# Reordering ScalarE's second exponentials, the transposed attention weights and the output projection in a fused decoder layer

**Profile.** One profiled execution on the slowest core, in us unless ns is written; L12 is line 12 of the kernel. 1 busy time (PEld: TensorE's weight loads), 2 busy tenths in 40 slices (PEclk: granted clock), 3 DMA queues, 4 the chain that ended last, 5 costly groups with the idle time before them and its releaser, 6 DMA issues.

```text
span 4570.3 us, 168690 instructions
## 1 busy us (share of the span) xinstructions
PE 4091.5 (90%) x67616; PEld 3495.5 (76%) x67616; DVE 3349.4 (73%) x9272; ACT 2816.9 (62%) x7622; POOL 2084.0 (46%) x2135
## 2 busy tenths in 40 slices
PE   6988989889898898988989898898988989889896
PEld 5877868778687776877778787787877868778685
DVE  5777677776777777777777876778777687777774
ACT  5666666656566565665666656566665666656664
POOL 3625435254452543535345353453635436354360
PEclk8999989999899998999999888998989989999898
DMA  3011020110201111010110201102011020110200
GB/s 123 6 57 46 31 72 13 57 38 31 73 13 57 37 40 64 13 66 28 40 64 13 74 20 39 64 13 74 20 46 58 13 77 17 48 55 22 68 6 22
DMA packets 40222, 196.56 MB, mean 43 GB/s; under 512 B 5744, under 2 KB 16256, under 8 KB 18816
## 3 DMA queue, kind: packets, MB, share of 16 engines
q1 hardware_dynamic: 39424, 185.50, 12.0%
HBM read 181.29 MB, written 4.19 MB: 41 GB/s over the span
## 4 chain that ended last, share of the span: by engine, by line
PE 70%; issue 11%; POOL 7%; ACT 7%; DVE 4%; SPq 0%; POOLq 0%; DMA 0%; DVEq 0%; ACTq 0%
PE bank L899 15%; PE bank L1076 6%; PE bank L1084 5%; PE bank L983 5%; PE bank L1123 5%; PE bank L1017 4%; PE bank L1105 3%; PE bank L1115 3%; PE bank L935 2%; ACT state_all L547 2%; PE bank L926 2%; PE bank L1096 2%; PE bank L1056 2%; PE bank L1028 2%; PE bank L1059 2%
## 5 line engine op out<-in xcount | busy, mean ns | idle before, releaser
L899 PE MATMUL bank<-xT,w_part 128*128 128x256 f32 x4096 | 1000.0, 402 | 6.5 <-DVE co L1462 3.7
L899 PEld LDWEIGHTS bank<-xT,w_part 128*128 128x128 f32 x4096 | 814.6, 202 | 162.2 <-issue 34.4
L1462 DVE SCALAR_TENSOR_TENSOR co<-bank,conv_w,co 128x253 f32<-128x253 f32 (+2 forms) x2016 | 799.4, 473 | 142.8 <-ACT co L529 142.8
L342 POOL TENSOR_TENSOR state_all<-state_all 128x512 f32<-128x512 f32 x112 | 141.9, 1267 | 963.7 <-ACT state_all L547 963.7
L529 ACT ACTIVATE co<-bank,conv_w 128x256 f32<-128x256 f32 x896 | 369.7, 479 | 253.7 <-PE bank L899 253.4
L614 ACT ACTIVATE desk<-bank 96x256 f16<-96x256 f32 x512 | 193.1, 377 | 343.1 <-PE bank L1017 340.9
L1545 DVE STREAM_TRANSPOSE desk<-desk 96x256 f16<-96x256 f16 x512 | 223.3, 436 | 159.9 <-ACT desk L614 152.5
L410 POOL TENSOR_TENSOR r_and_v<-space,c_ones 32x256 f32<-32x256 f32 x384 | 276.7, 721 | 120.8 <-PE bank L1076 92.7
L1017 PE MATMUL bank<-desk 32*32 32x64 f16 (+1 forms) x15360 | 267.0, 187 | 59.6 <-POOL desk L375 22.4
L380 POOL TENSOR_TENSOR space<-c_eye_b,space 96x256 f32<-96x256 f32 x128 | 92.8, 725 | 484.5 <-DVE space L1553 484.5
L1017 PEld LDWEIGHTS bank<-desk 32*32 32x32 f16 x15360 | 191.8, 93 | 143.8 <-issue 111.4
(11 more groups left out here) (247 smaller groups left out, 10204.7 us busy)
## 6 DMA issues: line engine op xcount, KB each, us to landing
w_part<-in_w_parts SPq DMA_DIRECT2D x160, 1024.0 KB, 4.9
xT<-in_xT SPq DMA_DIRECT2D x16, 256.0 KB, 5.0
x_tok<-in_x SPq DMA_DIRECT2D x16, 256.0 KB, 2.7
out_x<-x SPq DMA_DIRECT2D x16, 256.0 KB, 2.8
ctx_sb<-in_ctx SPq DMA_DIRECT2D x16, 77.0 KB
w_o<-in_w_o SPq DMA_DIRECT2D x1, 1024.0 KB, 4.9
xwq<-in_xwq SPq DMA_DIRECT2D x1, 512.0 KB, 6.1
xwk<-in_xwk SPq DMA_DIRECT2D x1, 512.0 KB, 6.2
```

The lines of the kernel that those rows point to most:

```text
L899: ins = MM(bank[GATE_BANKS[q] if n == EARLY else 4 + q][:, T * j:T * j + T], w_part[e][:, k, o:o + DH], xT[:, k, :], start=(k == 0), stop= ...
L1462: v.scalar_tensor_tensor(o, src[:, j, 0:T - late_by], conv_w[:, tile, k:k + 1], o, ALU.mult, ALU.add).then_inc(s["tap_v"], 1)
```

**Timings so far.**

| | before |
|---|---|
| median of 3 runs | 4577.61 us (4566.8 to 4597.56) |
| profiled execution, time | 4572.15 us |
| profiled execution, span | 4570.3 us |
| TensorE (PE) busy | 4091.5 us, 90% |
| VectorE (DVE) busy | 3349.4 us, 73% |
| ScalarE (ACT) busy | 2816.9 us, 62% |
| GpSimd (POOL) busy | 2084.0 us, 46% |
| mean granted TensorE clock | 0.913 of full speed |

**Reference program.**

```python
def delta_net(x):                        # x (16, 256, 256); 8 heads, 3 key/value pairs a token
    q, k, v = conv_silu(x @ Wq), conv_silu(x @ Wk), conv_silu(x @ Wv)   # causal, 4 taps
    beta = 2 * sigmoid(x @ Wb); g = -exp(A_log) * softplus(x @ Wa + dt_bias)
    q, k = l2norm(q) / sqrt(128), l2norm(k)
    for t in tokens:
        S = S * exp(g[t])
        for i in range(3):
            S = S + beta[t, i] * outer(k[t, i], v[t, i] - k[t, i] @ S)
        o[t] = q[t] @ S
    o = o * rsqrt(mean(o * o) + 1e-5) * rms_weight * silu(x @ Wg)
    return o @ Wo

def cross_attention(x, ctx):             # ctx (16, 77, 256); 16 heads of 16
    qk = heads(x @ Wq.T + bq) @ heads(ctx @ Wk.T + bk).T
    feats = [mean(qk / 4), mean(max(qk / 4)), mean(var(softmax(qk / 4)))]     # per head
    t = exp(clip(w3 @ gelu(w2 @ gelu(w1 @ feats + b1) + b2) + b3, log 0.1, log 10))
    return (softmax(qk / (2 * t)) @ heads(ctx @ Wv.T + bv)) @ Wo.T + bo

def ffn(x):
    h = x @ W1 + b1
    h = h + (cos(theta) * w_re + sin(theta) * w_im) * w_im * sin(theta + 0.1 * h) * 0.1
    return relu(h) @ W2 + b2

x = layernorm(x + delta_net(x))
x = layernorm(x + cross_attention(x, ctx))
x = layernorm(x + ffn(x))
```

**Change tried.** Three orders change; no instruction is added or left out. On ScalarE, the two exponentials of the final attention weights (`tail_weights`) go ahead of the decays' exponentials. The eight groups of transposes of the weights on TensorE and their evacuations on ScalarE are split four and four around part 4. On TensorE, the output projection of the first 128 tokens is cut: heads 0 to 2 in the step before the last, head 3 ahead of the last step's `outputs`, heads 4 to 7 behind it; the two banks of part 0 go one before and one behind `outputs_turned`, and the context's transposes move behind the projection of the second 128 tokens.

```diff
--- before.py
+++ after.py
@@ -767,8 +767,8 @@
                     act.wait_ge(s["d2_v"], 2 * b + t + 1)
                     A(ex[:, half(t), :], qk[:, half(t), :], ACT.Exp).then_inc(s["e2_a"], 1)
 
-            def tail_turned(b):
-                for q in range(8):
+            def tail_turned(b, quarters):
+                for q in quarters:
                     act.wait_ge(s["eT_ps"], 8 * b + q + 1)
                     A(exT[q // XG][:, XG * (q % XG):XG * (q % XG) + XG, :].rearrange("k r q -> k (r q)"), bank[q % 4][0:SK, :], ACT.Copy).then_inc(s["eT_a"], 1)
 
@@ -818,7 +818,7 @@
                     tail_scores(b)
                     tail_net(b)
                     tail_weights(b)
-                    tail_turned(b)
+                    tail_turned(b, range(8))
                     tail_values(b)
                     tail_x2(b)
                     tail_ffn(b)
@@ -829,11 +829,12 @@
                 part(b + 1, 1)
                 tail_scores(b)
                 part(b + 1, 2, late=lambda: tail_net(b))
+                tail_weights(b)
                 decays(b + 1)
-                tail_weights(b)
                 part(b + 1, 3)
-                tail_turned(b)
+                tail_turned(b, range(4))
                 part(b + 1, 4)
+                tail_turned(b, range(4, 8))
                 part(b + 1, 5)
                 tail_values(b)
                 part(b + 1, 6, mid=lambda: first_keys(b + 1), late=lambda: tail_x2(b))
@@ -925,15 +926,16 @@
                         pe.wait_ge(s["beta_s_a"], b + 1)
                     MM(bank[SEG_BANKS[q]][0:L, :], cst["after"][:], gtab[:, 16 * q:16 * q + 16, :], start=True, stop=True).then_inc(s["eseg_ps"], 1)
 
-            def project_out(b, t, more=False):
+            def project_out(b, t, heads=range(H), more=False):
 
                 if more and t == 1:
                     pe.wait_ge(s["zdec_v"], 2 * b + 3)
                     pe.wait_ge(s["eb_a"], 3 * b + 4)
                 pe.wait_ge(s["oT_v"], CH * b + CH // TT * (t + 1) + 1)
-                for h in range(H):
+                for h in heads:
                     ins = MM(bank[t][:, 0:D], oT[:, h, P * t:P * t + P], w_o[:, h, :], start=(h == 0), stop=(h == H - 1))
-                ins.then_inc(s["ao_ps"], 1)
+                if h == H - 1:
+                    ins.then_inc(s["ao_ps"], 1)
 
             def chunks(b, steps, mid=None, more=False):
                 def context_rows():
@@ -1143,16 +1145,21 @@
                     if state:
                         y(1)
                     if last:
+                        project_out(b, 0, range(3, 4))
                         outputs()
+                        project_out(b, 0, range(4, 8))
                         if more:
-                            part(b + 1, 0, banks=(2, 3))
+                            part(b + 1, 0, banks=(2,))
+                        outputs_turned()
+                        if more:
+                            part(b + 1, 0, banks=(3,))
+                        project_out(b, 1, more=more)
                         context_rows()
-                        outputs_turned()
-                        project_out(b, 0)
-                        project_out(b, 1, more)
                         keys_and_values()
                     if state and not last:
                         outer(0)
+                    if c == CH - 2:
+                        project_out(b, 0, range(3))
                     if front:
                         powers(1)
                         if c == 1 - SLOTS:
@@ -1265,11 +1272,11 @@
                 pe.wait_ge(s["h2_a"], b + 1)
                 MM(bank[2][:, 0:XH], tw23[64:P, :], h2[64:P, :], start=True, stop=True).then_inc(s["h3_ps"], 1)
 
-            def tail_weights(b, more):
+            def tail_weights(b, more, quarters):
 
                 if more:
                     pe.wait_ge(s["eseg_a"], 4 * b + 8)
-                for q in range(8):
+                for q in quarters:
                     if q % XG == 0:
                         pe.wait_ge(s["exn_v"], 2 * b + q // XG + 1)
                     if q >= 4:
@@ -1335,7 +1342,7 @@
                     tail_queries(b)
                     tail_scores(b)
                     tail_net(b)
-                    tail_weights(b, more)
+                    tail_weights(b, more, range(8))
                     tail_values(b)
                     tail_norm(b)
                     tail_x2(b)
@@ -1350,8 +1357,9 @@
                 tail_net(b)
                 decays(b + 1)
                 part(b + 1, 3)
-                tail_weights(b, more)
+                tail_weights(b, more, range(4))
                 part(b + 1, 4)
+                tail_weights(b, more, range(4, 8))
                 part(b + 1, 5)
                 tail_values(b)
                 part(b + 1, 6, mid=lambda: tail_norm(b))
```

**Outcome.** New time over old: 1.007, so slower.

| | before | after |
|---|---|---|
| median of 20 runs each | 4567.74 us (4556.28 to 4597.56) | 4600.91 us (4587.05 to 4621.48) |
| profiled execution, span | 4570.3 us | 4601.9 us |
| mean granted TensorE clock | 0.913 | 0.903 |

The ratio is 1.007 (95% interval 1.0056 to 1.0083): 0.7% slower, inside the 1% band, and clear of the scatter of the runs.

The account below looks back on a forecast made before the run. TensorE was taken to bind the kernel, through idle time and the lower clock that follows. Terms of -3.6 + 2.6 + 1.3 + 1.3 = +1.6 us a turn, times 15, gave +24 us; predicted 4598 us, range 4545 to 4640.

Parts of the forecast that it names:

- The bank's wait: Last decay product on TensorE: it needs bank 3, emptied by ScalarE only after the moved exponentials; +2.6 us a turn.
- The halves: Transposed weights split around part 4: banks empty in time, ending a 1.90 us wait, slower transposes and clock loss; -3.6 us.
- VectorE's earlier weights: VectorE has its weights some 3 us sooner, which nothing on TensorE was waiting for; no gain counted.
- The projection part: Output projection reordered on TensorE: step before grows 0.5 us, later waits of 1.7 and 0.7 us; net +1.3 us a turn.
- A lower clock behind the new gap: TensorE's clock falls behind the new gap in the output projection; perhaps +1.3 us a turn.
- the wait for the gated outputs: Second tile's projection, ready at 5.6 us, waits 1.7 us because VectorE's taps of bank 2 stand ahead of the gated outputs.

**Why the prediction was right in its sum, and where its terms were off.**

**The outcome and its main cause.** The change made the kernel 0.7% slower (4600.91 against 4567.74 us). The main cause is the order on ScalarE: the attention's second exponentials were put ahead of three short evacuations (0.2 to 0.3 us each) of a bank that the last of four decay products on TensorE needs. ScalarE idles 6.2 us for VectorE's scaled scores, then runs 2.6 us of exponentials, and TensorE waits 2.67 us, 42.2 us over the kernel. With the exponentials' move alone the kernel took 4619.15 against 4581.29 us, ratio 1.0068 (1.0049 to 1.0087). With the whole change but those three evacuations put first, the ratio fell from 1.007 to 0.9949 (0.9926 to 0.9972). The Trainium skill, "PSUM — Partial Sum Buffer", section "Engine vs sequencer instructions", says that the queues of ScalarE, VectorE and GpSimd are strict FIFO; the trace agrees, as the three evacuations, whose data were ready 7 us before, stood behind an instruction that was waiting for another engine.

**The bank's wait, predicted at +2.6 us a turn: right.** It was read from two rows: when the scaled scores are ready (VectorE's multiplications from 1156.27 us, behind the taps) and when the fourth product starts (1158.3 us). The wait measured 2.67 us; the stretch from the first product to part 3 of the next batch's projections grew by 3.0 us, and the one behind it shrank by 0.45 us.

**The halves, the split of the transposes around part 4, predicted at -3.6 us: right mechanism, too large a size.** The wait of 1.9 us went in every turn, but the lower clock behind it, put at 1.7 us a turn, was read in one turn and charged to all 15. In the trace of before, the stretch from the transposes to the values took 21.21 us in 4 turns and 19.58 us in the other 11; after, 17.40 us in all. That is 2.2 us in most turns, 3.8 in four, 2.6 on average. With the split alone the kernel took 4555.93 against 4581.29 us, 25 us less (ratio 0.9937), 1.7 us a turn. The Trainium skill, "TensorE: Matmul & The Clock Gate", section "What's actually happening", states of the start of a kernel that how many matmuls run at the low clock is run-variable. The traces here show variation of that kind later in a kernel: by the record of the granted clock, it fell behind the same 1.9 us gap in 4 turns of 15 before, in 2 of 15 with the exponentials' move alone, and in 10 of 15 with the projection part alone.

**That VectorE's earlier weights help nothing on TensorE: wrong by half a microsecond.** With the split alone, part 4 waits twice 0.34 us for VectorE's taps, and the stretch from the transposes to the values takes 17.95 us; with the exponentials moved as well, 17.40 us.

**The projection part, predicted at +1.3 us a turn: right for a turn, wrong for the kernel.** The step before the last grew by 0.39 us (0.5 predicted) and the stretch behind the last outputs by 1.03 us. In that stretch stands a wait of 1.84 us (1.7 predicted) for the gated outputs, which come behind 2.4 us of taps on VectorE. With those outputs put ahead of the taps, the ratio of the whole change fell from 1.007 to 1.0016. But the prediction summed one turn and multiplied by 15, and so put the last batch at nothing. There the same order saves time: the last batch took 243 to 245 us in the four traces with this part and 253 to 255 us in the four without, 4.3 us of it from the last outputs to x1's transposes (15.3 before, 11.0 after). So the part is worth 21 - 10 = +11 us by the traces. Leaving it out of the whole change gave a ratio of 1.0041, about 13 us less than 1.007; alone it measured 1.0005 (0.9984 to 1.0025), an interval that reaches to 11 us.

**A lower clock behind the new gap, predicted at +1.3 us: wrong.** In no turn of any kernel did the granted clock fall between the last outputs and x1's transposes. This term was a guess, and no row of the kernel before gave it. A rise of similar size came elsewhere: the recurrence of the next batch took 149.10 us against 147.91, with 28.3 us a batch at the low clock against 23.8 (summed from the record of the granted clock, 14 batches). In single traces this is hardly clear of the scatter, as single batches differ by 10 us. The granted clock of all runs says more. Taking 2 x (1 - clock) x span as an estimate of the time at the low clock, the 12 runs with the exponentials' move and the split together have 901 us on average and the 23 runs of before beside them 799. The longer stretch of the decay products, all at the low clock, is 45 us of this, so 57 us or more lie elsewhere. By the same estimate the split alone has 845, the exponentials alone 849 (45 of them in the longer stretch) and the projection part alone 820, beside 827 before. That points to the split, but each of these differences is uncertain by 15 to 20 us, and the cause stays open.

**The sum: right on the whole, in part by luck.** The forecast was -3.6 + 2.6 + 1.3 + 1.3 = +1.6 us a turn, +24 us in 15. The traces give +2.7 us a turn and 9 us less in the last batch, +31.6 us, and the medians +33 us. Without the guessed clock term the forecast would have been +0.3 us a turn, 5 us in all: that term did not come where it was put, and a rise in the recurrence (+1.2 us), which the forecast did not have, stood in for it. The gain of the halves was put 1 us too large and the last batch left out, and these two errors partly cancel. That 4598 us came within 3 us of 4600.91 is luck too, as the median of three runs that it starts from, 4577.61 us, lay 9.9 us above the median of 20. What was right for its stated reason is the wait for the bank, and the wait for the gated outputs.

**What to carry to other kernels.**

When an instruction is moved ahead on an in-order engine, ask when its input is ready, not how long it runs: 2.6 us of exponentials blocked the queue for 8.8 us. Split the group behind it, and let the short evacuations that free a shared bank go first; here that turned +0.7% into -0.5%. Before a gap's lower clock is charged to every round, look at several rounds of the trace. And price the last round by itself: what delays a round with work behind it can shorten the one without.

**What the hardware showed that was not expected.**

Gaps of the same length had different effects. Before the second half of the transposes a gap of 1.9 us was followed by the half clock in 4 of 15 turns of the kernel before, and in 10 of 15 with the projection part alone; a gap of 1.84 us ahead of the output projection was followed by it in none of 15. And the clock stayed at 0.50 through the decay products in all 15 turns, before the change also, though TensorE was busy without a break. The kernel before, view by windows:

```profile
1153.00:1160.00 7.00, 7.00 (x10) 1.99 (x9) 6.00 (x12) 2.28 (x6) 0.00 (x0) 0.50 0.00 0
1160.00:1169.00 9.00, 9.00 (x36) 7.62 (x36) 7.12 (x9) 5.40 (x10) 0.00 (x0) 0.80 0.00 0
```

These matmuls use 32 rows of the array and 512 columns; the clock came back only in part 3, whose matmuls use all 128 rows. Whether the rows are the reason no run here tells.
